# Second stage of a two-stage transformer kernel reordered: copies before squares, key turn beside the scores, norms two half tiles ahead, feed-forward spread over nine half tiles

### What is the reference?

```python
def attn_layer(x, Wqkv, qs, ksc, Wo):
    q, k, v = split(x @ Wqkv)                    # 16 heads of 64
    q, k = l2norm(q) * qs, l2norm(k) * ksc
    q = q * cos * scale + rotate_half(q) * sin * scale
    k = k * cos / scale + rotate_half(k) * sin / scale
    return local_attention(q, k, v) @ Wo         # softmax(8 q k^T + mask) v
def ffn_layer(x, g, bln, W1, b1, W2, b2):
    xn = layernorm(x) * g + bln
    a, gate = split(xn @ W1 + b1)                # 341 wide each
    return a * gelu(gate) @ W2 + b2
for i in range(6):
    x = attn_layer(shift_tokens(x), ...) + x
    x = ffn_layer(shift_tokens(x), ...) + x
```

### What does the change do?

The operations stay as they are; what changes is their order in each engine's list, and the half tile in which some are done.

- PE: the keys of the next half tile are turned straight after the scores, the queries are turned after the two value projections (before, between the two projections of queries and keys), and weighing follows the first value projection.
- ACT: the even keys are copied first, the queries before both squares and before the last two of the eight exponentials; the inverse norm stands before the squares.
- DVE: the inverse of the sums is taken in the next half tile; the odd keys are copied before the sums of squares; the turned probabilities are copied after them.
- POOL: keys and queries are normalised two half tiles ahead (before, one), after the division.
- Feed-forward: its pieces get new places, and it runs from half tile 1 of the next item into half tiles 0 to 2 of the one after; the three matmuls of its last product stand in half tiles 7, 8 and 9, its addition in 10. Three half tiles are appended at the end for the last item, and one more item is written out ahead of the loop.

```diff
@@ -709,62 +709,79 @@
                     pe.wait_ge(S["prod"], n * HCH + i)
                 pe.matmul(pf[0:HROWS[i], :], w1[:, i * P:i * P + HROWS[i]], xn[:], start=True, stop=True).then_inc(S["a_mm"], 1)
 
-            def ffn_down(n):
-                pe.wait_ge(S["prod"], n * HCH + HCH)
-                for i in range(HCH):
-                    m = pe.matmul(pf[:], w2[0:HROWS[i], i], hidden[0:HROWS[i], i], start=(i == 0), stop=(i == HCH - 1))
-                m.then_inc(S["w2_mm"], 1)
-
-            def ffn_share(n, k):
-
-                if k == (2, 0):
+            def ffn_down(n, i):
+                if i == 0:
+                    pe.wait_ge(S["prod"], n * HCH + HCH)
+                m = pe.matmul(pf[:], w2[0:HROWS[i], i], hidden[0:HROWS[i], i], start=(i == 0), stop=(i == HCH - 1))
+                if i == HCH - 1:
+                    m.then_inc(S["w2_mm"], 1)
+
+            def ffn_share(n, i, place):
+
+                if not held(n):
+                    return
+                at = (i, place)
+                if at == (2, "values"):
                     pe.wait_ge(S["ln_lead"], n + 1)
                     pe.wait_ge(S["ln_lag"], n + 1)
+                    if past(n):
+                        pe.wait_ge(S["y2"], n)
                     mean(pf, n + 2 * BATCH)
-                elif k == (2, 1):
+                elif at == (3, "keys"):
                     variance(pf, n + 2 * BATCH)
-                elif k == (3, 1):
+                elif at == (3, "project"):
                     ffn_gate(n, 0)
-                elif k == (4, 0):
+                elif at == (4, "keys"):
                     ffn_gate(n, 1)
-                elif k == (4, 1):
+                elif at == (4, "project"):
                     ffn_gate(n, 2)
-                elif k == (5, 0):
+                elif at == (5, "keys"):
                     ffn_up(n, 0)
-                elif k == (5, 1):
+                elif at == (5, "queries"):
                     ffn_up(n, 1)
-                elif k == (6, 0):
+                elif at == (6, "keys"):
                     ffn_up(n, 2)
-                elif k == (7, 0):
-                    ffn_down(n)
+                elif at == (7, "keys"):
+                    ffn_down(n, 0)
+                elif at == (8, "weigh"):
+                    ffn_down(n, 1)
+                elif at == (9, "score"):
+                    ffn_down(n, 2)
 
             def slot(n, i):
                 here, last, earlier = unit(n, i), unit(n, i - 1), unit(n, i - 2)
                 after, ahead, beyond = unit(n, i + 1), unit(n, i + 2), unit(n, i + 4)
+
+                def ffn(place):
+                    ffn_share(n - 2, i + UNITS, place)
+                    ffn_share(n - 1, i, place)
+
                 if held(here[0]):
                     score(*here)
+                ffn("score")
+                if held(after[0]):
+                    turn_qk(*after, 1)
+                ffn("keys")
+                if held(ahead[0]):
+                    project_v(*ahead, 0)
                 if held(earlier[0]):
                     weigh(*earlier)
-                if held(ahead[0]):
-                    project_v(*ahead, 0)
-                if held(after[0]):
-                    turn_qk(*after, 1)
+                ffn("weigh")
                 if held(ahead[0]):
                     project_v(*ahead, 1)
+                ffn("values")
+                if held(after[0]):
+                    turn_qk(*after, 0)
+                ffn("queries")
                 if held(last[0]):
                     turn(*last)
                 if held(earlier[0]) and i % 2 == 1:
                     turn_y(earlier[0], earlier[1] // 2)
-                if held(n - 1):
-                    ffn_share(n - 1, (i, 0))
                 if held(beyond[0]):
                     project_qk(*beyond, 0)
-                if held(after[0]):
-                    turn_qk(*after, 0)
+                ffn("project")
                 if held(beyond[0]):
                     project_qk(*beyond, 1)
-                if held(n - 1):
-                    ffn_share(n - 1, (i, 1))
 
             def item(n):
                 for i in range(UNITS):
@@ -772,7 +789,8 @@
 
             item(-1)
             item(0)
-            with pe.Fori(1, LAST) as n:
+            item(1)
+            with pe.Fori(2, LAST) as n:
                 item(n)
             item(LAST)
 
@@ -791,6 +809,8 @@
                     turn_out(0)
                 if 1 <= i < BATCH - 1:
                     turn_out(i)
+            for i in range(3):
+                slot(ITEMS + 1, i)
             turn_out(BATCH - 1)
 
 
@@ -1049,51 +1069,61 @@
                 dve.scalar_tensor_tensor(out=y_of(n), in0=pf[:], scalar=b2[:, bass.ds(n // BATCH, 1)], in1=y_of(n),
                                          op0=ALU.add, op1=ALU.add).then_inc(S["y2"], 1)
 
-            def ffn_share(n, k):
-
-                if k == (1, 0):
+            def ffn_share(n, i, place):
+
+                if not held(n):
+                    return
+                at = (i, place)
+                if at == (1, "late"):
                     shift_for_ffn(n)
-                elif k == (2, 0):
+                elif at == (2, "sums"):
                     ffn_centre(n)
-                elif k == (3, 1):
+                elif at == (3, "early"):
                     ffn_scale(n)
-                elif k == (5, 1):
+                elif at == (5, "early"):
                     ffn_product(n, 0)
-                elif k == (6, 0):
+                elif at == (5, "late"):
                     ffn_product(n, 1)
-                elif k == (6, 1):
+                elif at == (6, "keys"):
                     ffn_product(n, 2)
-                elif k == (7, 1):
+                elif at == (10, "rotary"):
                     add_ffn(n)
 
             def slot(n, i):
                 here, last, earlier = unit(n, i), unit(n, i - 1), unit(n, i - 2)
                 after, passed, beyond = unit(n, i + 1), unit(n, i + 3), unit(n, i + 4)
+
+                def ffn(place):
+                    ffn_share(n - 2, i + UNITS, place)
+                    ffn_share(n - 1, i, place)
+
                 if held(here[0]):
                     row_max(*here)
                 if held(passed[0]):
                     rotate(*passed, 1)
+                ffn("rotary")
+                if held(last[0]):
+                    inverse_sum(*last)
+                if held(after[0]):
+                    copy_odd_keys(*after)
+                ffn("keys")
+                if held(passed[0]):
+                    sum_squares(*passed, 0)
+                ffn("early")
                 if held(earlier[0]) and i % 2 == 1:
                     copy_y(earlier[0], earlier[1] // 2)
-                if held(after[0]):
-                    copy_odd_keys(*after)
+                if held(passed[0]):
+                    sum_squares(*passed, 1)
+                ffn("sums")
+                if i in (3, 7) and held(n + 1):
+                    split_for_qkv(n + 1, i // 4)
                 if held(last[0]):
                     copy_turned(*last)
                 if held(earlier[0]) and i % 2 == 1:
                     add_attention(earlier[0], earlier[1] // 2)
-                if held(n - 1):
-                    ffn_share(n - 1, (i, 0))
-                if held(passed[0]):
-                    sum_squares(*passed, 0)
-                    sum_squares(*passed, 1)
-                if i in (3, 7) and held(n + 1):
-                    split_for_qkv(n + 1, i // 4)
-                if held(n - 1):
-                    ffn_share(n - 1, (i, 1))
+                ffn("late")
                 if held(beyond[0]):
                     rotate(*beyond, 0)
-                if held(here[0]):
-                    inverse_sum(*here)
 
             def item(n):
                 for i in range(UNITS):
@@ -1110,7 +1140,8 @@
             dve.memset(k_bd[D:P, :, 0], 0.0).then_inc(S["k_zero"], 1)
             item(-1)
             item(0)
-            with dve.Fori(1, LAST) as n:
+            item(1)
+            with dve.Fori(2, LAST) as n:
                 item(n)
             item(LAST)
             for i in range(UNITS):
@@ -1305,52 +1338,52 @@
                 act.activation(hidden[:], hidden[:], ACT.Gelu).then_inc(S["gelu"], 1)
                 act.preload_act_table_set("natural_log_exp_and_others")
 
-            def ffn_share(n, k):
-
-                if k == (2, 0):
+            def ffn_share(n, i, place):
+
+                if not held(n):
+                    return
+                at = (i, place)
+                if at == (2, "late"):
                     square_centred(n + 2 * BATCH)
-                elif k == (3, 0):
+                elif at == (3, "early"):
                     inverse_deviation(pf, n + 2 * BATCH)
-                elif k == (4, 0):
+                elif at == (3, "queries"):
                     ffn_gate(n, 0)
-                elif k == (4, 1):
+                elif at == (4, "early"):
```

(47 more changed lines are left out.)

### What does the profiler show before the change?

The page is one execution under the profiler, slowest core; times in us unless marked ns, Lnnn a source line. Parts: engine busy times, 40 slices in busy tenths (PEclk is TensorE's granted clock), DMA queues, the critical chain, the costliest instruction groups (busy, mean ns, idle before and its releaser), DMA issues.

```text
span 4878.1 us, 137383 instructions
## 1 busy us (share of the span) xinstructions
PE 4088.5 (84%) x44560; PEld 2909.7 (60%) x44560; DVE 3399.7 (70%) x7019; ACT 3150.6 (65%) x10869; POOL 2360.0 (48%) x2203
## 2 busy tenths in 40 slices
PE   7888888878888888888888888888888888888887
PEld 5666666656656565555556555655655665556654
DVE  6666666667777677777777777777777777677764
ACT  4555555547666666767666666667666666667665
POOL 2000000026565656566656566565565566656653
PEclk9999999999999999999999999999999999999998
DMA  1111111112222322223222222222232222322222
GB/s 36 58 58 47 57 46 51 46 44 61 56 52 56 86 60 56 54 53 90 59 54 53 54 72 70 57 56 56 52 87 60 52 56 55 84 61 54 55 52 66
DMA packets 218120, 284.07 MB, mean 58 GB/s; under 512 B 70356, under 2 KB 88146, under 8 KB 217810
## 3 DMA queue, kind: packets, MB, share of 16 engines
q1 hardware_dynamic: 204754, 254.52, 20.9%
q0 software_dynamic: 13056, 25.17, 1.8%
HBM read 48.79 MB, written 29.36 MB: 16 GB/s over the span
## 4 chain that ended last, share of the span: by engine, by line
issue 39%; PE 27%; POOL 16%; ACT 10%; DVE 5%; DMA 1%; ACTq 0%; POOLq 0%; SPq 0%; DVEq 0%
POOL qkn L1396 7%; POOL qkn L1386 5%; PE ps L610 4%; PE po L639 4%; ACT pp L1291 4%; PE pj L395 3%; PE pj L397 2%; PE pj L396 2%; POOL pp L1403 2%; PE px L693 2%; DVE n L953 2%; ACT qv L1265 2%; PE ps L606 2%; PE po L715 2%; PE pt L621 2%
## 5 line engine op out<-in xcount | busy, mean ns | idle before, releaser
L1386 POOL TENSOR_TENSOR qkn<-qkn,rot 128x512 f32<-128x512 f32 x768 | 980.9, 1277 | 1505.1 <-DVE rot L942 1504.5
L1291 ACT ACTIVATE pp<-ps,nm 128x64 f32<-128x64 f32 x3072 | 930.8, 313 | 485.0 <-DVE nm L963 484.4
L395 PE MATMUL pj<-w_hl,x_lo 128*128 128x512 f32 x1600 | 844.9, 528 | 54.0 <-ACT qv L1278 41.7
L1396 POOL TENSOR_TENSOR qkn<-qkn,rn 128x512 f32<-128x512 f32 x768 | 801.0, 1043 | 2.8 <-ACT rn L1243 2.4
L1231 ACT ACTIVATE sq<-pj 128x512 f32<-128x512 f32 x768 | 465.7, 606 | 327.7 <-PE pj L397 219.8
L941 DVE TENSOR_TENSOR qkn<-pj,tab_c 128x512 f32<-128x512 f32 x768 | 526.8, 686 | 189.5 <-ACT sq L1231 159.3
L396 PE MATMUL pj<-w_hl,x_hi 128*128 128x512 f32 x1600 | 636.1, 398 | 0.0
L397 PE MATMUL pj<-w_hl,x_hi 128*128 128x512 f32 x1600 | 636.0, 398 | 0.0
L1291 ACT ACTIVATION_READ_ACCUMULATOR pp<-ps,nm 128x1 f32 x3072 | 632.4, 206 | 0.0
L1278 ACT ACTIVATE qv<-pj 128x512 f32<-128x512 f32 x768 | 455.4, 593 | 209.3 <-PE pj L397 207.9
L963 DVE TENSOR_REDUCE nm<-ps 128x8 f32<-128x512 f32 x384 | 265.6, 692 | 401.3 <-PE ps L610 401.2
(11 more groups left out here) (133 smaller groups left out, 7326.5 us busy)
## 6 DMA issues: line engine op xcount, KB each, us to landing
vw<-qv SPq DMA_DIRECT2D x3072, 64.0 KB, 2.0
wsplit<-w_hl SPq DMA_DIRECT2D x48, 512.0 KB, 3.1
w_hl<-wsplit POOLq DMA_DIRECT2D x48, 512.0 KB, 4.8
raw<-in_Wqkv SPq DMA_DIRECT2D x24, 256.0 KB, 2.8
sq<-in_Wqkv SPq DMA_DIRECT2D x6, 512.0 KB, 3.8
w_ffn<-in_Wo SPq DMA_DIRECT2D x6, 512.0 KB, 5.0
x_tok<-in_x SPq DMA_DIRECT2D x8, 256.0 KB, 4.9
x<-xin SPq DMA_DIRECT2D x8, 256.0 KB, 2.2
```

Source lines behind the costliest of these rows:

```text
L395: pe.matmul(bank, a_lo, b_hi, start=True, stop=False)
L1291: m = act.activation(v[:, h], ps[i % 2][:, h * D:(h + 1) * D].rearrange("p (f k) -> p f k", f=2), ACT.Exp, bias=nm[:, i % 2, h:h + 1], acc ...
L1386: pool.tensor_tensor(v, v, rot[:, k], ALU.add).then_inc(S["added"], 1)
L1396: pool.tensor_tensor(v, v, rn[:, t, lo:lo + 8].unsqueeze(2).to_broadcast([P, 8, D]), ALU.mult).then_inc((S["q_normed"], S["k_normed"])[k], 1)
```

### How long did it take before?

| | |
|---|---|
| time, median of 3 runs | 4901.71 us (4876.02 to 4909.82) |
| time of the profiled execution | 4879.75 us |
| its span | 4878.1 us |
| mean granted TensorE clock | 0.962 of full speed |
| PE busy in the span | 4088.5 us (84%) |
| DVE busy | 3399.7 us (70%) |
| ACT busy | 3150.6 us (65%) |
| POOL busy | 2360.0 us (48%) |

### What did the forecast say?

The prediction took a ring between TensorE and ScalarE to bound the second stage. 4.5 + 2.5 - 0.5 = 6.5 us an item, 48 times, is 312 us; 4,901.7 less that gave about 4,590 us, range 4,440 to 4,760 us.

### Did it help?

New time over old: 0.9531, so faster.

The changed kernel takes 4662.39 us (median of 4 runs, 4655.3 to 4677.07) against 4894.78 us for the kernel before in the same job: a ratio of 0.9531, 95% interval 0.9488 to 0.9574. That is 232 us less. The forecast was 4,590 us with a range of 4,440 to 4,760 us.

A forecast was written before the change was run, and what follows sets the result against it.

The forecast's parts named there:

- the scores waited for the query copy: Second stage: TensorE idles 5.7 us an item until ScalarE has copied the turned queries; about 4.5 us taken as gone.
- the feed-forward pieces further apart wait less: Feed-forward products on TensorE: they idle 4.5 us an item together; with pieces further apart, 2.5 us taken as gone.
- the 0.5 us an item for new waits: Second stage: a charge of 0.5 us an item for waits that the new order was likely to bring.
- a later division and for the odd keys: New waits expected: division after the moved inverse sum, odd keys copied just before the query turn; charged 0.5 us an item.
- the ring of TensorE and ScalarE: Second stage: TensorE and ScalarE wait on each other every half tile and bound it, 78.0 us an item.
- VectorE as the new limit, the strongest way to the other side: VectorE, 70% busy, bounds; each of 384 half tiles takes 0.2 us more, about 4,980 us; slower by over 1%: 0.06.
- 7.0 were counted: Gains counted per item on TensorE: 4.5 us at the query copy and 2.5 us at the feed-forward pieces.
- the 6.5 us forecast: Second stage: net gain per item, 4.5 + 2.5 - 0.5 us, 48 times, 312 us.

### Why was the prediction right, and where its terms were off?

The main cause of the measured gain: TensorE no longer stands still for the copy of the turned queries ahead of each set of scores, nor for VectorE ahead of the feed-forward products. These idle times, 57.8 us and 30.7 + 14.4 us in ten items before, are 0.0 after, and an item takes 73.3 us where it took 77.8. The whole is 232 us faster, ratio 0.953; with the closing branch of TensorE's loop announced to the instruction fetch in both kernels, so that neither idles at the loop's head, the new orders are worth 375 us, 4,855 to 4,480 us.

- **That the scores waited for the query copy, and that an earlier copy removes this, was right; its size was taken too small.** The prediction took 4.5 of 5.7 us an item as gone. All of it went. With the queries turned and copied late again, the wait came back at about 6 us an item and the kernel took 5,011 us.
- **That the feed-forward pieces further apart wait less was right, and again too small.** The prediction took 2.5 of 4.5 us an item as gone; all 4.5 went. With the pieces back in seven half tiles the kernel took 4,979 us.
- **The term that failed is the 0.5 us an item for new waits.** They came to 6.7 us: 4.3 us at the head of TensorE's loop and 2.4 us where the turned sum waits for VectorE. The prediction had looked for a later division and for the odd keys, and these showed no large wait: in 2,000 us of the changed kernel TensorE waited 0.7 us for the division, 7.9 us at the turns for the even keys that ScalarE copies, and no wait is put down to VectorE's copy of the odd keys.
- **The larger of the two is not a wait for another engine but the head of TensorE's loop.** At the start of most passes TensorE idles before the first scores, 2.5 us in one pass, and 1.8 us in the middle of them, where the program has no wait, and then runs at a granted clock of 0.50 (1.2 GHz) for 4 us. One instruction a pass that announces the closing branch removed the gaps and brought 182 us. The likely reason why the change made them worse is how it was written: one more item stands ahead of the loop, since the feed-forward now reaches two items back, and this shifts the loop's code. The extra item alone, in the kernel before, was enough to bring the second gap; the changed kernel without it was not run. The Trainium skill, page "Runtime: NRT & Kernel Launch", section "Instruction fetch mechanics", says that a taken branch whose target is not in the window of loaded instructions forces a fetch before execution goes on. The gaps and the 182 us agree with it.
- **The loop's head cost the old orders little.** The kernel before had such gaps in some passes, 29.6 us in all, and announcing the branch brought 47 us there. With the extra item written out in the kernel before, its instruction traffic rose from 3.67 to 8.21 MB and a gap of 1.9 us an item appeared, yet it took only 0.5% longer. There TensorE waits for the copy of the queries in most half tiles, and a late start can be taken up by the next wait. That it is taken up there is argued from the waits and not shown by a run.
- **The idle times were summed as if each part of the change earned its own. That sum came out near by luck.** Undoing one part of two cost 348 and 317 us, more than the whole brought, and the early query copy alone, in the kernel before, made it 4.6% slower (5,120 us), above all because the turns then wait for norms that GpSimd makes too late: 186.4 us in 2,000 us, 13.7 before. So the ring of TensorE and ScalarE that the prediction named was not the only one: another, through VectorE's rotation and GpSimd's norms, lay close behind it and had no term in the sum. The early copy and the spread feed-forward are each needed; that the norms two half tiles ahead are needed too is argued from that wait. Norms one half tile ahead within the new lists, and the spread feed-forward alone within the old ones, were not run.
- **VectorE as the new limit, the strongest way to the other side, came true in part.** In half tiles 2 and 3 of an item the chain of waits runs over VectorE, from 3026.28 to 3042.34 us in one item, and VectorE's busy share rose from 70% to 77%. The price that shows on TensorE is the 2.4 us an item at the turned sum, not 0.2 us in each half tile as the prediction put it. What it would bring to move the copy of the sum ahead of the feed-forward's scaling on VectorE was not run.

In sum, per item: the waits removed were 5.8 + 4.5 us where 7.0 were counted, the new ones 6.7 where 0.5 were counted; another 1.1 us went at the projections and the weighing, which no term had. TensorE's idle time fell from 12.1 to 7.6 us an item over ten items, near enough to the 6.5 us forecast to land inside the range, by two errors that work against each other.

### What carries over to other kernels?

When engines run fixed lists and meet at semaphores, a wait that is removed moves to the next operation in the ring unless that one also starts earlier: follow the moved operation through every engine back to itself before pricing it. Before writing one more copy of a loop's body ahead of it, look at the instruction queue and at idle time without a releaser at the head of a pass, above all where TensorE has become the limit; a gap inside a run of matmuls without waits is the sign. Undo parts one at a time: if each costs more than the whole gained, they are one change, and something else in it is losing time.

### What did the runs show of the hardware that was not expected?

**VectorE operations that wait for GpSimd.** Three groups of VectorE in the kernel before, 2000 to 4000 us:

```profile
L957 DVE TENSOR_SCALAR n<-n 128x32 f32<-128x32 f32 x101 | 18.3, 181 | 3.5
L1035 DVE TENSOR_TENSOR xn<-xn,hidden 128x512 f32<-128x512 f32 x25 | 17.3, 692 | 0.8
L1014 DVE TENSOR_SCALAR x_hi<-yT 64x256 fp32r x51 | 14.9, 291 | 1.6
```

and the same operations in the changed kernel:

```profile
L1055 DVE TENSOR_TENSOR xn<-xn,hidden 128x512 f32<-128x512 f32 x27 | 53.0, 1964 | 0.0
L977 DVE TENSOR_SCALAR n<-n 128x32 f32<-128x32 f32 x108 | 51.4, 476 | 3.7
L1034 DVE TENSOR_SCALAR x_hi<-yT 64x256 fp32r x54 | 38.5, 712 | 1.7
```

The means rise from 692 to 1964, 181 to 476 and 291 to 712 ns, at the same shapes. In the kernel before none of the 101 of L957 took longer than 183 ns. All three read and write SBUF only; those that read PSUM (L941, now L961, 686 and 685 ns) did not change. Nor did the sums of the squares (L953, now L973, 678 and 680 ns), which read SBUF too, so reading SBUF alone does not bring it. In order of time, changed kernel, one case of L977 on VectorE and the GpSimd operation beside it:

```profile
3031.79 1.29 POOL L1419 TENSOR_TENSOR qkn<-qkn,rot 128x512 f32<-128x512 f32 x1
...
3032.21 0.92 DVE L977 TENSOR_SCALAR n<-n 128x32 f32<-128x32 f32 x1
```

L977 ends at 3033.13 us, 0.05 us after GpSimd's 3033.08 (3031.79 + 1.29). So it goes each time: all 54 of L977 between 2000 and 3000 us end 0.03 to 0.05 us after an operation of GpSimd, and they last from 0.24 to 1.06 us. They were held until GpSimd was done. The Trainium skill, page "SBUF — State Buffer", section "SBUF: two separate sides", says that VectorE and GpSimd share one pair of SBUF ports as a lock which one instruction holds to its end; this case agrees. The new order puts these operations beside GpSimd's work. By these means they account for some 158 of VectorE's 205 us of extra busy time, an estimate with 48, 192 and 96 of them in the whole stage.
